# A clipped matrix product at the end of a two-layer kernel, in 8 pieces of 1024 columns instead of 16 of 512

**Profile.** One profiled execution on the slowest core, in us unless ns is written; L12 is line 12 of the kernel. 1 busy time (PEld: TensorE's weight loads), 2 busy tenths in 40 slices (PEclk: granted clock), 3 DMA queues, 4 the chain that ended last, 5 costly groups with the idle time before them and its releaser, 6 DMA issues. The chain is left out here.

```text
span 1301.6 us, 29864 instructions
## 1 busy us (share of the span) xinstructions
PE 1243.8 (96%) x9114; PEld 998.5 (77%) x9114; DVE 1063.4 (82%) x2018; ACT 914.6 (70%) x1491; POOL 773.9 (59%) x881
## 2 busy tenths in 40 slices
PE   7999999996999999999999999999999999899986
PEld 4777777774788887787878877787888887688875
DVE  4878888885888888879888889779889877488887
ACT  3778888884777777677777777677777776677750
POOL 3765666662566656556656666656666624378880
PEclk9999999997999999999999999999999999999998
DMA  4511001000976776876877776876877775111004
GB/s 121 113 28 32 28 28 32 28 20 13 227 174 173 184 170 165 192 168 157 193 167 170 183 175 159 190 167 157 195 174 173 185 184 129 41 30 30 18 1 129
DMA packets 126148, 159.55 MB, mean 123 GB/s; under 512 B 20840, under 2 KB 59504, under 8 KB 126064
## 3 DMA queue, kind: packets, MB, share of 16 engines
q1 hardware_dynamic: 124974, 158.16, 50.3%
q10 hardware_dynamic: 1090, 0.43, 0.1%
HBM read 152.25 MB, written 6.29 MB: 122 GB/s over the span
## 5 line engine op out<-in xcount | busy, mean ns | idle before, releaser
L1036 DVE TENSOR_TENSOR e_m<-e_pu,raw 128x1024 f32<-128x1024 f32 x256 | 309.8, 1211 | 94.8 <-ACT e_pu L1099 67.7
L1099 ACT ACTIVATE e_pu<-e_pu 128x1024 f32<-128x1024 f32 x256 | 258.6, 1010 | 161.8 <-PE e_pu L1135 160.1
L1109 ACT CAST e_mh<-e_m 128x1024 fp32r<-128x1024 f32 x256 | 268.0, 1047 | 46.4 <-DVE e_m L1036 45.5
L955 POOL TENSOR_TENSOR e_ml<-e_m,e_mh 128x1024 fp32r<-128x1024 f32 x80 | 193.0, 2415 | 125.2 <-ACT e_mh L1109 125.0
L1041 DVE TENSOR_TENSOR e_ml<-e_m,e_mh 128x1024 fp32r<-128x1024 f32 x176 | 238.7, 1356 | 21.6 <-ACT e_mh L1109 20.9
L1133 PE MATMUL e_pu<-r_xh,wuh 128*128 128x512 f32 x528 | 215.1, 407 | 2.5 <-PEq L208 1.9
L1144 PE MATMUL e_py<-e_mh,wdh 128*128 128x512 f32 x528 | 208.4, 395 | 3.0 <-ACT held L1086 3.0
L1134 PE MATMUL e_pu<-r_xh,wul 128*128 128x512 f32 x528 | 209.4, 397 | 0.0
L1135 PE MATMUL e_pu<-r_xl,wuh 128*128 128x512 f32 x528 | 209.3, 396 | 0.0
L1145 PE MATMUL e_py<-e_mh,wdl 128*128 128x512 f32 x528 | 209.2, 396 | 0.0
L1148 PE MATMUL e_py<-e_ml,wdh 128*128 128x512 f32 x528 | 168.2, 397 | 1.1 <-DVE e_ml L1041 0.5
(11 more groups left out here) (230 smaller groups left out, 2353.0 us busy)
## 6 DMA issues: line engine op xcount, KB each, us to landing
raw<-gates_scratch SPq DMA_DIRECT2D x512, 256.0 KB, 4.3
x_res<-in_x_dram SPq DMA_DIRECT2D x64, 64.0 KB, 1.8
xcT<-in_ctxT_dram SPq DMA_DIRECT2D x64, 64.0 KB, 1.9
held<-in_ctx_dram SPq DMA_DIRECT2D x32, 128.0 KB, 2.1
out_dram<-t_res SPq DMA_DIRECT2D x16, 256.0 KB, 2.3
raw<-in_L_ffn_W_up_dram SPq DMA_DIRECT2D x4, 512.0 KB, 4.3
raw<-in_L_ffn_W_down_dram SPq DMA_DIRECT2D x4, 512.0 KB, 6.0
gates_scratch<-raw SPq DMA_DIRECT2D x16, 128.0 KB, 2.3
```

The lines of the kernel that those rows point to most:

```text
L955: nc.gpsimd.tensor_tensor(flat(ml[k][:]), flat(m[k][:]), flat(mh[k][:]).bitcast(F32), ALU.subtract).then_inc(m_low[1], 1)
L1036: nc.vector.tensor_tensor(flat(m[r % 3][:]), flat(pu[r % 3][:]), flat(gt[i % SPREAD]), ALU.mult).then_inc(gated, 1)
L1099: nc.scalar.activation(flat(pu[k][:]), flat(pu[k][:]), ACT.Silu).then_inc(silued, 1)
L1109: nc.scalar.copy(flat(mh[k][:]), flat(m[k][:])).then_inc(m_high, 1)
```

**Timings so far.**

- time, median of 3 runs: 1302.91 us (1301.41 to 1303.1)
- the profiled execution's own time: 1303.5 us
- its span: 1301.6 us
- TensorE busy: 1243.8 us (96%)
- VectorE busy: 1063.4 us (82%)
- first clip of `ternary` begins: 1275.97 us
- last product begins: 1296.83 us
- last sum begins: 1298.03 us

**Task.**

```python
def _L1_ffn_ref(x, weight, ln_gamma, ln_beta):
    ...
    xn = (x - mu) * jax.lax.rsqrt(var + LN_EPS) * ln_gamma + ln_beta
    beta = jnp.mean(jnp.abs(weight))
    w_q = jnp.clip(ste_round(weight / (beta + EPS)), -1.0, 1.0)
    gamma = jnp.max(jnp.abs(xn))
    xq = jnp.clip(xn * QB / gamma, -QB + EPS, QB - EPS)
    y = jnp.einsum('bsd,du->bsu', xq, w_q)
    return y * (gamma * beta / QB)
...
x = x + _L1_ffn_ref(_layernorm(x, axis=-1), L1_ffn_weight, L1_ffn_ln_gamma, L1_ffn_ln_beta)
return x
```

**Change tried.** The pieces get 1024 columns (8 tiles) and become 8 in number, all written out, with no hardware loop. The clip writes back into `xnT`, so the buffers `xq` and their wait go. The clips run two pieces ahead of the sums. The product has three PSUM tensors of two banks each instead of two of one bank, and waits for the sum three pieces before. The buffers `res` hold 8 tiles, and each store moves 512 KB.

```diff
-def ternary(nc, cst, x_res, xnT, amax, out, sem, chunks=TILES // 4):
+def ternary(nc, cst, x_res, xnT, amax, out, sem):
+    CHUNKS = TILES // 8
...
-        xq = sb("t_xq", [P, 2, 4, P])
-        res = sb("t_res", [P, 4, 4, D])
+        res = sb("t_res", [P, 4, 8, D])
...
-        py = [mem.enter_context(nc.psum_tensor(f"t_py{i}", [P, 4, P], F32)) for i in range(2)]
+        py = [mem.enter_context(nc.psum_tensor(f"t_py{i}", [P, 8, P], F32)) for i in range(3)]
...
+        def columns(c):
+            return xnT[:, c * 1024:c * 1024 + 1024]
...
-                def clip(c, k):
-                    at_least(dve, multiplied, c - 1)
-                    nc.vector.tensor_scalar(xq[:, k % 2].rearrange("p j t -> p (j t)"), xnT[:, bass.ds(c * 512, 512)],
-                                            bound[:, 0:1], bound[:, 1:2], ALU.min, ALU.max).then_inc(clipped, 1)
-
-                def sum_up(c, k):
-                    at_least(dve, multiplied, c + 1)
-                    at_least(dve, stored[k], c // 4 * 16 if isinstance(c, int) else (c - k) * 4)
-                    nc.vector.scalar_tensor_tensor(res[:, k].rearrange("p j d -> p (j d)"), py[k % 2][:].rearrange("p j d -> p (j d)"),
-                                                   cst["beta"][:], x_res[:, bass.ds(c * 4, 4), :].rearrange("p j d -> p (j d)"),
+                def clip(c):
+                    nc.vector.tensor_scalar(columns(c), columns(c), bound[:, 0:1], bound[:, 1:2], ALU.min, ALU.max).then_inc(clipped, 1)
+
+                clip(0)
+                clip(1)
+                for c in range(CHUNKS):
+                    if c + 2 < CHUNKS:
+                        clip(c + 2)
+                    dve.wait_ge(multiplied, c + 1)
+                    at_least(dve, stored[c % 4], c // 4 * 16)
+                    nc.vector.scalar_tensor_tensor(res[:, c % 4].rearrange("p j d -> p (j d)"), py[c % 3][:].rearrange("p j d -> p (j d)"),
+                                                   cst["beta"][:], x_res[:, 8 * c:8 * c + 8, :].rearrange("p j d -> p (j d)"),
                                                    ALU.mult, ALU.add).then_inc(summed, 1)
-                pipeline(dve, chunks, 5, 4, in_order(((clip, 0), (sum_up, 1)), chunks))
...
-                def multiply(c, k):
-                    at_least(pe, clipped, c + 1)
-                    at_least(pe, summed, c - 1)
-                    for j in range(4):
-                        ins = nc.tensor.matmul(py[k % 2][:, j, :], xq[:, k % 2, j, :], cst["wt"][:], start=True, stop=True)
+                for c in range(CHUNKS):
+                    pe.wait_ge(clipped, c + 1)
+                    at_least(pe, summed, c - 2)
+                    for j in range(8):
+                        ins = nc.tensor.matmul(py[c % 3][:, j, :], columns(c)[:, j * P:(j + 1) * P], cst["wt"][:], start=True, stop=True)
                     ins.then_inc(multiplied, 1)
-                pipeline(pe, chunks, 5, 4, in_order(((multiply, 0),), chunks))
...
-                def store(c, k):
-                    wait_apart(sp, summed, c + 1, idle["sp"])
-                    sp.dma_start(out[bass.ds(c * 4, 4)].rearrange("j p d -> p j d"), res[:, k]).then_inc(stored[k], 16)
-                pipeline(sp, chunks, 5, 4, in_order(((store, 1),), chunks))
+                for c in range(CHUNKS):
+                    sp.wait_ge(summed, c + 1)
+                    sp.dma_start(out[8 * c:8 * c + 8].rearrange("j p d -> p j d"), res[:, c % 4]).then_inc(stored[c % 4], 16)
```

More of the change, by code:

```diff
@@ L1609, in ternary @@
         stored = [sem(f"t_stored{i}") for i in range(4)]
-        idle = {e: sem(f"t_idle_{e}") for e in ("dve", "sp")}
+        def columns(c):
+            return xnT[:, c * 1024:c * 1024 + 1024]
         with nc.Block() as block:
@@ L1643, in _ @@
                 nc.tensor.matmul(pg[:, P:P + 1], cst["ones"][0:1, :], grow[:], start=True, stop=True).then_inc(across, 1)
-                def multiply(c, k):
-                    at_least(pe, clipped, c + 1)
-                    at_least(pe, summed, c - 1)
-                    for j in range(4):
-                        ins = nc.tensor.matmul(py[k % 2][:, j, :], xq[:, k % 2, j, :], cst["wt"][:], start=True, stop=True)
+                for c in range(CHUNKS):
[3 more added lines that the diff above has]
+                        ins = nc.tensor.matmul(py[c % 3][:, j, :], columns(c)[:, j * P:(j + 1) * P], cst["wt"][:], start=True, stop=True)
                     ins.then_inc(multiplied, 1)
-                pipeline(pe, chunks, 5, 4, in_order(((multiply, 0),), chunks))
             @block.sync
             def _(sp):
-                def store(c, k):
-                    wait_apart(sp, summed, c + 1, idle["sp"])
-                    sp.dma_start(out[bass.ds(c * 4, 4)].rearrange("j p d -> p j d"), res[:, k]).then_inc(stored[k], 16)
-                pipeline(sp, chunks, 5, 4, in_order(((store, 1),), chunks))
+                for c in range(CHUNKS):
+                    sp.wait_ge(summed, c + 1)
+                    sp.dma_start(out[8 * c:8 * c + 8].rearrange("j p d -> p j d"), res[:, c % 4]).then_inc(stored[c % 4], 16)
                 for q in stored:
-                    sp.wait_ge(q, 16 * (chunks // 4))
+                    sp.wait_ge(q, 16 * (CHUNKS // 4))
 def host_tables():
```

**Estimate beforehand.** The prediction took TensorE to set the pace of the last 26 us, with VectorE close behind. Terms -1.0 (TensorE ends earlier) + 0.5 (last sum) + 0.85 (last store) = +0.3 us on 1302.9 gave 1303.1 us, range 1300.9 to 1304.9.

**Effect.** The edit hardly moved the run time (-0.25%).

| | before | after |
|---|---|---|
| time, median of 16 runs each | 1303.47 us (1301.41 to 1304.37) | 1300.41 us (1298.45 to 1301.19) |
| ratio to before, 95% interval | | 0.9975 [0.9967, 0.9982] |
| the profiled execution: its time, its span | 1303.5, 1301.6 us | 1301.19, 1299.3 us |
| first clip to end of span | 25.63 us | 22.88 us |

The change is 3.1 us faster. The last stage accounts for it: from the first clip to the end of the span the traces differ by 2.75 us. The stages before it end up to 3 us earlier or later from one execution to the next (the first clip begins between 1273.7 and 1276.9 us in the six traces of this study), so the stage is compared by its own length.

What follows compares the result with a forecast made beforehand.

Steps and rivals of the forecast that it cites:

- TensorE "sets the pace": Last stage: eight passes of an old piece take 1.17 us, so seven further pieces at 2.34 us are 16.4 us.
- Start of TensorE 0.5 us later: Start of the last stage: the first clip has 1024 columns, so TensorE starts about 0.5 us later, at 1277.0.
- The first 16 passes again 3.56 us: First 16 TensorE passes of the last stage: they cost 3.56 us, the same as before.
- VectorE 2.3 us a piece, just keeping up: Clip and sum in the last stage: VectorE needs about 2.3 us for a piece and just keeps up.
- Last sum 0.5 us longer: End of the last stage: the last sum covers 1024 columns and takes 0.75 us plus about 0.5 us.
- Last store 0.85 us more: End of the span: 256 KB more in the last store adds an estimated 0.85 us to the 2.3 us landing.
- The slower outcome: Last store's landing 2.3 us more, TensorE's second piece 1.2 us more: about 1305.9 us; chance of slower 0.07.
- the sum -1.0 + 0.5 + 0.85: Whole last stage: TensorE's gain, the longer last sum and the longer last store give +0.3 us, about nothing.

**Why the prediction was wrong.**

The prediction said "about nothing", 1303.1 us in a range from 1300.9 to 1304.9; measured were 1300.41 us against 1303.47 before.

The main cause: after the change TensorE works through the stage without a wait, and its 112 passes at the full clock take 12.48 us instead of 17.88. The prediction had these passes at 16.4 us, a gain of 1.5 us (1.0 us with its later start taken off); it was 5.40.

**The step that failed: TensorE "sets the pace" at 1.17 us for the eight passes of an old piece, so a piece of 1024 columns takes 2.34 us.** That 1.17 us was a latency, from the start of the first pass to the end of the last as the chain of waits has it. In a stream without waits a pass takes 12.48 / 112 = 0.111 us, eight of them 0.89 us. The other 0.28 us do not grow with the group: with pieces of 1024 columns and clips one piece ahead, 16 passes that start after a wait took 2.07 us, 0.29 us more than 16 x 0.111. A group pays this part when it starts after a wait, and from piece to piece of the changed kernel's stream it is gone. Multiplying the latency by the number of pieces took the waits of the old schedule for work of the engine. The trace of before could have told: in the 17.88 us stretch matrix instructions were recorded as busy for 15.94 us (89%), but weight loads for 13.37 (75%); after the change weight loads are busy 12.27 of 12.48 us (98%). The Trainium skill, "Perfetto Trace Analysis", section "Identifying the Most-Contended Engine", names the share of peak arithmetic and the busy share of weight loads, not that of matmuls, as the measures of how near TensorE is to its limit, and its section "Tensor Engine Instruction (MATMUL, LD_WEIGHTS)" says that a recorded end of a matmul is estimated. The numbers above agree with the first; no run here shows the second.

What set the pace before was a chain. VectorE's program was sum, clip, sum, clip; a sum waits for its product, the next clip stands behind it, and the next product but one waits for that clip. Two old pieces cost sum 0.67 + clip 0.55 + product 1.17 + hand-overs 0.06 = 2.45 us. One round in the timeline of the kernel before, from one sum to the next but one (two products, 16 passes, show as one group):

```profile
1282.61 0.75 DVE L1633 SCALAR_TENSOR_TENSOR t_res<-t_py,beta,x_res 128x512 f32<-128x512 f32 x1
1283.27 0.54 DVE L1627 TENSOR_SCALAR t_xq<-xnT,t_bound 128x512 f32<-128x512 f32 x1
...
1283.87 2.27 PE L1649 MATMUL t_py<-wt,t_xq 128*128 128x128 f32 x16 [0.18 <-DVE t_xq L1627]
...
1285.06 0.75 DVE L1633 SCALAR_TENSOR_TENSOR t_res<-t_py,beta,x_res 128x512 f32<-128x512 f32 x1
```

Both the larger pieces and the earlier clips shorten it, as the pace for 1024 columns at the full clock shows, all with the loop written out:

| | clips one piece ahead, two PSUM tensors | clips two pieces ahead, three |
|---|---|---|
| pieces of 512 columns | 2.45 us (chain) | 2.23 us (VectorE back to back) |
| pieces of 1024 columns | 2.08 us (chain) | 1.78 us (TensorE without waits) |

Larger pieces alone save 0.38 us, the earlier clips alone 0.22, both 0.67. Over seven pieces that is 4.7 us, and writing out the loop gives 0.82 us more (measured alone, over 13 of the 16 pieces), 5.5 us in all against the 5.40 measured. Call the left column the old order, the right one the new. The whole stages, from the first clip to the end of the span in one execution each: 25.63 us before, 24.10 with 1024 columns and the old order, 24.01 with 512 columns and the new order, 22.88 with both.

The time of the whole kernel does not tell all of them apart. It was 0.9984 of before [0.9975, 0.9992] with 1024 columns and the old order, 0.9976 [0.9968, 0.9985] with 512 columns and the new order, and 0.9975 [0.9967, 0.9982] with both. The new order alone, with the loop written out, thus reached as much as the whole change, within these intervals. Larger pieces let TensorE end earlier, but their last sum and store are longer; what they add in total to the new order is not shown. The 1.13 us between the two stages does not show it: in the one execution with 512 columns and the new order the clock rose late, the third sum came 0.49 us later than in the trace of before, and one sum waited 0.46 us for a store.

**The other terms.**

- Start of TensorE 0.5 us later: it was 0.26, since the first clip took 0.82 us and not 1.0. Of a clip, 512 more columns cost 0.27 us (0.538 to 0.804), of a sum 0.53 us (0.750 to 1.276). The Trainium skill, "VectorE: DVE Perf Modes", section "The perf-mode tier table", has float32 `tensor_scalar` from SBUF at 2×, and its part "Why PSUM operands drop a tier" holds float32 operations that read PSUM, as the sum does, to 1×; 0.27 against 0.53 us agrees.
- The first 16 passes again 3.56 us: 3.75. The granted clock averaged 0.56 before and 0.53 after over these passes, that is mostly the lower of its two levels, 1.2 of 2.4 GHz. In the trace of before it averaged 0.82 from 1271 to 1274 us, where TensorE was busy for 0.44 of 3.00 us, and 0.50 from there to the first pass.
- VectorE 2.3 us a piece, just keeping up: it needs 1.92 us, more than TensorE's 1.78. Three PSUM pairs and the two clips made in advance let it fall behind without stopping TensorE, and the last two sums, with no clip between, catch up (the recorded wait before the last sum is for its product again).
- Last sum 0.5 us longer: 0.53, right.
- Last store 0.85 us more: 1.67 (4.49 us from the last sum to the end, 2.82 before). The estimate, the rate of a full queue for 256 KB more, was near the 1.0 us by which a store of 512 KB with nothing before it lands later (3.3 us against 2.3). What it left out is that a faster stage fills the queue: the stores that went at 180 to 222 GB/s and a DMA share of 0.59 to 0.70 now go at 270 to 282 GB/s and 0.92 to 0.95, and behind the last sum another store is still on its way, which makes the last landing 4.0 us. With each store issued as two halves the end stayed at 4.55 us, so the number of stores is not the reason. The stretch, its length, busy time (and instructions) of PE, PEld, DVE, ACT, POOL, the granted clock, the DMA share and GB/s, first before, then after:

```profile
1290.00:1293.00 3.00, 2.64 (x19) 2.11 (x18) 2.52 (x6) 0.00 (x0) 0.00 (x0) 1.00 0.70 222
...
1290.00:1293.00 3.00, 3.00 (x30) 3.00 (x29) 3.00 (x3) 0.00 (x0) 0.00 (x0) 1.00 0.93 270
1293.00:1296.00 3.00, 0.49 (x5) 0.30 (x3) 1.35 (x2) 0.00 (x0) 0.00 (x0) 1.00 0.95 282
```

- The slower outcome, a last landing of twice the time and a second piece of TensorE as slow as the first: the landing grew by 1.7 us and not 2.3, and the passes behind the first 16 ran at the full clock.

So the sum -1.0 + 0.5 + 0.85 should have been (-5.40 + 0.46) + 0.53 + 1.67 = -2.74 us, where the bracket answers to the -1.0. The errors in the passes and in the last store have opposite signs, so the forecast came out nearer than its terms were.

What stays open: which part of the new order's gain needs the third PSUM tensor beside the earlier clips, what larger pieces add to that order in total, why a single store of 256 KB took up to 4.1 us in the three kernels with pieces of 512 columns, and why the clock rose later in some executions. The last two do not explain the difference between before and after: in the trace of before no sum is recorded as waiting for a store, and after the change the first 16 passes took 0.20 us longer, not shorter.

**What to carry to other kernels.**

The time of a group of matmuls between two waits is a latency; its throughput is read from a stretch in which the engine has no wait, or from the busy share of weight loads. Before multiplying a group by a count, follow one round of the dependences through both engines: if it closes in a ring of sum, clip and product, larger pieces and running the producer further ahead each shorten it, and together they reach the next limit. A shorter round need not show in the whole time, though: here the producer further ahead did as much alone as with larger pieces, as far as the spread of the runs lets one see, and the end of the changed stage, with its larger last sum and store, was 2.19 us longer. And a stage that ends in stores passes part of a gain on to the DMA queue.

**What was not expected of the hardware.**

The clip of 1024 columns costs 0.80 us where two of 512 cost 1.00, against 1.28 and 1.42 us for the sums (0.67 + 0.75). By these durations 0.27 of the 0.54 us of a 512-column clip do not grow with its columns, and 0.22 of the 0.75 us of a sum: the fixed part is the larger share of the cheaper operation. And 4.2 MB of stores that follow one another go at 270 to 282 GB/s, at 0.92 to 0.95 of the DMA engines' time, so the 22.88 us stage is now within a few microseconds of what its stores need: an estimate, 4.19 MB at 282 GB/s are 14.9 us behind a first sum that ends 5.9 us into it, 20.8 us.
